# Output projection of a recurrence in three fp16 products instead of one fp32 product

**Profiler page.** How to read it: one execution, slowest core, us unless ns; L and a number is a source line. 1 busy time by engine, 2 the same in 40 slices (tenths; PEclk the granted TensorE clock), 3 DMA queues, 4 the chain that set the end, 5 groups by cost and what they waited for, 6 DMA issues and landing times.

```text
span 525.6 us, 11660 instructions
## 1 busy us (share of the span) xinstructions
PE 394.8 (75%) x3037; PEld 274.5 (52%) x3037; DVE 337.3 (64%) x806; ACT 281.6 (54%) x616; POOL 288.4 (55%) x320
## 2 busy tenths in 40 slices
PE   0434443858699998989898998989898989886632
PEld 0223321323466675766676676767676766653321
DVE  6878887666465665656474656656474746456895
ACT  0645544542546556564747475665647474844342
POOL 4443777877224727282645446372827454567872
PEclk9999997786799999999999999999999999996875
DMA  5836311332211111111111111111111110005437
GB/s 148 254 107 137 68 52 51 107 109 77 51 28 29 45 37 37 42 34 42 36 41 33 47 28 47 37 37 42 37 42 32 44 37 26 22 22 170 160 110 214
DMA packets 49853, 35.77 MB, mean 68 GB/s; under 512 B 6729, under 2 KB 45266, under 8 KB 49794
## 3 DMA queue, kind: packets, MB, share of 16 engines
q1 hardware_dynamic: 44834, 24.77, 17.6%
q0 software_dynamic: 4960, 10.27, 6.4%
HBM read 16.87 MB, written 18.14 MB: 67 GB/s over the span
## 4 chain that ended last, share of the span: by engine, by line
PE 53%; POOL 17%; issue 14%; ACT 6%; DVE 6%; DMA 1%; SPq 1%; ACTq 0%; POOLq 0%; DVEq 0%
PE y_ps L1169 15%; POOL slots L405 12%; PE state_ps L1100 9%; PE h_ps L1159 4%; PE h_ps L1161 3%; PE h_ps L1160 3%; PE turn_ps L1142 3%; ACT L504 2%; DVE stats L674 2%; PE misc_ps L1043 2%; PE misc_ps L1045 2%; PE misc_ps L1044 2%; PE misc_ps L1108 2%; PE misc_ps L1079 1%; ACT h_act L542 1%
## 5 line engine op out<-in xcount | busy, mean ns | idle before, releaser
L419 POOL DMA_INDIRECT mixed<-silu,slot x91 | 89.5, 984 | 154.7 <-DVE silu L931 142.1
L1169 PE MATMUL y_ps<-w_sb,h_act 128*128 x728 | 101.5, 282 | 7.2 <-ACT h_act L542 7.2
L1169 PEld LDWEIGHTS y_ps<-w_sb,h_act 128*128 128x128 f32 x728 | 88.4, 192 | 10.5 <-issue 8.7
L921 DVE SCALAR_TENSOR_TENSOR mix<-y_ps,slot,ya 128x128 f32<-128x128 f32 x91 | 31.9, 350 | 86.1 <-ACT ya L547 86.1
L405 POOL DMA_INDIRECT slots<-row,place_u x64 | 66.3, 1035 | 27.7 <-issue 19.2
L542 ACT ACTIVATE h_act<-h_ps 128x512 f32<-128x512 f32 x91 | 54.4, 598 | 48.4 <-PE h_ps L1161 48.2
L481 ACT ACTIVATE proj<-misc_ps 128x448 f32<-128x448 f32 x64 | 34.7, 542 | 76.4 <-PE misc_ps L1079 74.8
L1100 PE MATMUL state_ps<-kv,tri 128*128 128x512 f32 x120 | 68.3, 652 | 7.1 <-DVE qs L862 5.8
L1159 PE MATMUL h_ps<-slot_t,w_hi 128*128 128x128 f16 x364 | 71.4, 221 | 2.8 <-issue 1.6
L1160 PE MATMUL h_ps<-slot_t,w_hi 128*128 128x128 f16 x364 | 70.7, 219 | 0.0
L1161 PE MATMUL h_ps<-slot_t,w_lo 128*128 128x128 f16 x364 | 70.7, 219 | 0.0
(11 more groups left out here) (269 smaller groups left out, 790.5 us busy)
## 6 DMA issues: line engine op xcount, KB each, us to landing
slot<-slots SPq DMA_DIRECT2D x91, 65.5 KB, 1.9
xs<-in_L_attn_inputs_dram SPq DMA_DIRECT2D x32, 128.0 KB, 2.6
out_dram<-xs SPq DMA_DIRECT2D x32, 128.0 KB, 2.0
slots<-pad SPq DMA_DIRECT2D x55, 65.5 KB
back<-mixed SPq DMA_DIRECT2D x7, 256.0 KB, 3.0
mixed<-silu,slot POOLq DMA_INDIRECT x91, 2.3
w_raw<-in_L_ffn_w_dram SPq DMA_DIRECT2D x1, 1024.0 KB, 7.3
w_sb<-in_L_ffn_w_dram SPq DMA_DIRECT2D x2, 512.0 KB, 8.7
```

Of the source, the lines that this page charges most:

```text
L419: pool.indirect_dma_start(mixed[:, :], bass.IndirectOffsetOnAxis(slot[u % RING][:, TOKEN:TOKEN + 1].bitcast(U32), 0), silu[u // 2 % SILU][ ...
L1169: m = pe.matmul(y_ps[u % 2][:, i * P:(i + 1) * P], h_act[u % 3][:, (2 * i + f) * P:(2 * i + f + 1) * P], w2_sb[f][:, bass.ds(experts[u][i] ...
```

**Old kernel.**

- median of 3 runs: 526.44 us (525.65 to 527.61)
- profiled execution: its time / its span: 527.31 us / 525.6 us
- busy, share of the span: TensorE / VectorE / ScalarE / GpSimd: 75% / 64% / 54% / 55%
- granted TensorE clock, mean: 0.941 of full speed
- `out_proj`, main loop and end: 13 and 3 blocks, four fp32 products each
- 137 to 480 us: busy TensorE / VectorE / ScalarE / GpSimd: 310.9 / 203.3 / 205.6 / 173.9 of 343 us
- 480 to 527 us: the same: 22.2 / 33.9 / 15.3 / 30.3 of 47 us

**Task.**

```python
xn = layernorm(x)
q, k, v, kg = heads(xn @ Wq), heads(xn @ Wk * SCALE), heads(xn @ Wv), heads(xn @ Wg1 @ Wg2)
gate = silu(xn @ Wg + bg)
# per head and token: state = state * exp(log_sigmoid(kg) / 16) + k v^T ; o = q . state
o = layernorm_of_each_head(gla_scan(q, k, v, log_sigmoid(kg) / 16))
s = (gate * o) @ Wo                      # the output projection
g = silu(moe_top2_of_8(xn))              # experts: gelu(xn @ w1[e]) @ w2[e], weighted
return x + s * g
```

**Patch.**

`wo` is split once at the start into fp16 halves `wo_hi` and `wo_lo` by two VectorE instructions. `go_t` becomes a pair of fp16 halves: ScalarE copies the bank into the high half, VectorE subtracts it from the bank to give the low half (`low_go`, at e = 3 of a step, and in three places after the loop). `out_proj` and the next user of the bank wait for the low half. Each fp32 product becomes three fp16 products.

```diff
-        go_t = sb("go_t", [P, TOK])
+        go_t = sb("go_t", [P, 2, TOK], F16)
...
             def keep_go(m, bank):
                 wait(act, go_turned, m + 1)
                 wait(act, wo_done, m)
-                act.activation(go_t[:, :], bank[:, :], ACT.Copy).then_inc(go_t_done, 1)
+                act.activation(go_t[:, 0, :], bank[:, :], ACT.Copy).then_inc(go_high, 1)
...
                 dve.tensor_copy(wall_hi[:, :], wall[:, :]).then_inc(wprep, 1)
+                dve.tensor_copy(wo_hi[:, :], wo[:, :]).then_inc(wo_split, 1)
                 dve.wait_ge(wprep, 9)
                 dve.tensor_tensor(wall_lo[:, :], wall[:, :], wall_hi[:, :], ALU.subtract).then_inc(split_done, 1)
+                dve.wait_ge(wo_split, 1)
+                dve.tensor_tensor(wo_lo[:, :], wo[:, :], wo_hi[:, :], ALU.subtract).then_inc(wo_split, 1)
...
+            def low_go(m, bank):
+                wait(dve, go_high, m + 1)
+                wait(dve, wo_done, m)
+                dve.tensor_tensor(go_t[:, 1, :], bank[:, :], go_t[:, 0, :], ALU.subtract).then_inc(go_t_done, 1)
+
...
                     if 1 <= k and e == 1:
                         log_gate(k)
+                    if 2 <= k and e == 3:
+                        low_go(k - 2, misc_ps[0])
                     if e == 3:
                         gate_silu(k)
...
                 sum_keys(FAR, i)
+            low_go(FAR - 1, turn_ps)
             add_cross(FAR, misc_ps[1])
...
                 sum_keys(FAR + 1, i)
+            low_go(FAR, turn_ps)
             add_cross(FAR + 1, y_ps[1])
...
-            for b in range(6, blocks):
+            for b in range(6, 9):
+                add_back(b)
+            low_go(FAR + 1, turn_ps)
+            for b in range(9, blocks):
                 add_back(b)
...
             def out_proj(m, bank):
                 wait(pe, go_t_done, m + 1)
+                wait(pe, wo_split, 2)
...
-                    i = pe.matmul(bank[:, c], go_t[:, c], wo[:, :], start=True, stop=True)
+                    i = three(bank[:, c], go_t[:, 0, c], go_t[:, 1, c], wo_hi[:, :], wo_lo[:, :])
                 i.then_inc(wo_done, 1)
```

More of the change, by code:

```diff
@@ L86, in gla_moe_kernel @@
         w2_sb = [sb(f"w2_sb{f}", [P, EXPERTS * P]) for f in range(FH)]
-        wo = sb("wo", [P, P])
+        wo_hi, wo_lo = sb("wo_hi", [P, P], F16), sb("wo_lo", [P, P], F16)
         ident = sb("ident", [P, P])
@@ L110, in gla_moe_kernel @@
             w1_raw = eb("w1_raw", [P, EXPERTS, 256])
-            wall = eb("wall", [P, CW])
+            wall, wo = eb("wall", [P, CW]), eb("wo", [P, P])
             wg1_in, wg2_in, router_in = eb("wg1_in", [P, 16]), eb("wg2_in", [16, KW]), eb("router_in", [EXPERTS, P])
@@ L164, in gla_moe_kernel @@
             sem("consts"), sem("pad_made"), sem("tokens_made"), sem("w1_high"), sem("w1_split"))
-        wprep, wprep_pe, split_done, bg_split = sem("wprep"), sem("wprep_pe"), sem("split_done"), sem("bg_split")
+        wprep, wprep_pe, split_done, bg_split, wo_split = sem("wprep"), sem("wprep_pe"), sem("split_done"), sem("bg_split"), sem("wo_split")
         bias_ready = sem("bias_ready")
@@ L187, in gla_moe_kernel @@
         gate_t_done, gate_done, o_n_done, go_done = sem("gate_t_done"), sem("gate_done"), sem("o_n_done"), sem("go_done")
-        go_turned, go_t_done, wo_done, attn_done = sem("go_turned"), sem("go_t_done"), sem("wo_done"), sem("attn_done")
+        go_turned, go_high, go_t_done, wo_done, attn_done = sem("go_turned"), sem("go_high"), sem("go_t_done"), sem("wo_done"), sem("attn_done")
         slot_loaded = [sem(f"slot_loaded{i}") for i in range(RING)]
```

**Predicted.** TensorE paces the kernel from 137 to 480 us, but the gelu wait limits the projection's place; after 489 us VectorE works almost without a gap. Sum: 526.4 + 1.2 + 2.1 + 0.2 - 0.5 = 529.4 us, range 526.8 to 531.5.

**Effect.** The kernel needs nearly the same time, 0.35% more.

The changed kernel takes 528.86 us (median of 17 runs) against 526.64 us for the kernel before (17 runs beside them). The ratio is 1.0035 with a 95% interval of 1.0025 to 1.0046: 1.8 us slower, 1.3 to 2.4 us. The medians themselves lie 2.2 us apart; what follows goes by the ratios.

What follows compares the result with a forecast made beforehand.

Steps and rivals of the forecast that it cites:

- The projection's 3.8 us: Output projection, 137 to 480 us: 0.29 us saved thirteen times falls into the gelu wait; 0 to 0.5 us gained.
- In a step the pass delays the addition of the cross part: VectorE's added pass moves the addition back about 0.5 us, the fourth input projection about 0.1 us; 12 steps, 1.2 us.
- The same 0.1 us in the step after those eleven: The delay of about 0.1 us per step, counted alike in each of 12 steps.
- Three low halves of 0.69 us are 2.1 us there: After 489 us VectorE works almost without a gap; three added passes cost 2.1 us, not all swallowed by its 1.36 us gap.
- The split of the weight, 0.2 us: At the kernel's start, splitting the weight adds perhaps 0.2 us.
- The way to the other side, 524.5 us: Steps' gelu wait not binding, projection's 3.8 us comes through, VectorE's passes hide: about 524.5 us; faster by over 0.5%: 0.05.

**Why the prediction was right, and where its sum was not.**

The prediction said 529.4 us, 3.0 us slower, because VectorE's new pass costs time and the shorter projection saves next to none; 528.86 us was measured, slower by 1.8 us (1.3 to 2.4 us) than the kernel before beside it. The direction is right, and both reasons in the main; the size isn't, and the closeness of the two times is in part luck: errors in the terms cancelled, and the kernel before took 526.64 us beside the change where the sum started from 526.44 us. The main cause is shown: with VectorE's passes taken out and the twelve fp16 products kept, the kernel took 525.37 us, a ratio of 0.9982 to the kernel before where the full change has 1.0035, so the passes cost 2.8 us (1.8 to 3.8 us) and turn a gain of 0.9 us into a loss of 1.8 us.

- *The projection's 3.8 us would fall into TensorE's wait for the gelu (between an expert's first product, the up product, and its second, the down product), leaving 0 to 0.5 us.* Right that little comes through, and that the gelu sets the pace there: in the step read, the down product behind it starts 4.95 or 4.96 us after the first table load with four fp32 products, twelve fp16 products or four fp16 products in the projection. Wrong in where the time goes: in the changed kernel the wait for the gelu got shorter (7.2 to 6.3 us), and the pause ahead of the up product before it grew from 1.6 to 5.5 us. Why TensorE pauses there stays open; the profile names no cause. With the projection cut further, to a single fp16 product per tile (0.22 in place of 0.96 us, 9.6 us in 13 steps), the kernel took 0.9995 of the time before (0.9977 to 1.0014), and these two waits together grew by 7.6 us, in part at a clock that had fallen to half (last section); six steps in which it stayed at full took 28.69 us in the mean where the kernel before took 28.67 us. The size may have been a little low: the twelve products without VectorE's pass gained 0.9 us (0.2 to 1.7 us), the four products 0.3 us (-0.7 to 1.2 us). The Trainium skill, page "FP8 and Floating Point Precision", section "TensorE Precision Notes", counts four passes through the array for a true fp32 product; the trace agrees, 0.24 us for an fp32 product and 0.056 us for an fp16 one. By that count three fp16 products in place of an fp32 one save a quarter, an estimate; the rows have 0.29 of 0.96 us.
- *In a step the pass delays the addition of the cross part (the share of earlier tokens, which VectorE adds) by about 0.5 us and with it the fourth input projection by about 0.1 us, in each of 12 steps.* Right in mechanism. In the eleven steps of the main loop that are full of expert products it comes to 1.17 us, about the size that was said, but by an average: in the step near 304 us, from which the 0.1 us was read, the addition came 0.2 us later and the projection 0.03 us, and nothing was lost; in others the step grew by 0.15 to 0.29 us. In one of these the addition came 0.39 us later with the pass than without it, the projection and the rest of the step 0.29 us. With the pass moved behind the addition the kernel took 526.09 us, a ratio of 0.9998 where the pass ahead of it (in the steps only) has 1.0017, and the eleven steps 313.92 us in place of 314.60 us. So in these profiles a good half of the price is that of standing ahead of the addition; where the rest comes from isn't shown.
- *The same 0.1 us in the step after those eleven* was too small. Behind the pass that step has no expert products left that could hide a delay: TensorE waited 1.89 us for the addition there, the addition came 0.60 us later than without the pass, and so did the projection. With the eleven steps' 1.17 us that makes 1.8 us; the kernel with passes in the steps only took 1.8 us (0.7 to 2.9 us) more than the one without any.
- *"Three low halves of 0.69 us are 2.1 us there"*, for VectorE's passes for the last three blocks, after the loop: the term that was too large. With the low half made after the loop alone the kernel took 525.93 us, 0.5 us more than with none, and leaving just these three out of the change saved 0.9 us (527.59 us); each difference is uncertain by about 1 us. The passes do lie on VectorE's chain, and its last addition started 2.03 us later. But the queue of the 28 stores waited for VectorE 2.3 us in all while issuing before and 2.9 us after, and ended only 1.55 us later. The rest is not separated: the same stretch also holds a change of TensorE's clock, below.
- *The split of the weight, 0.2 us*: no run measures it. The stretch before the eleven steps varies by 2 us between profiles, whatever the change.
- *The way to the other side, 524.5 us*: that sum doesn't follow from its terms. With 3.8 us gained and all passes hidden it is 522.6 us.

So the sum had errors both ways: the steps cost 1.2 + 0.6 us where 1.2 us was counted, the passes after the loop 0.5 to 0.9 us where 2.1 us was counted, and the projection gained 0.9 us where 0.5 us was. Measured that way the sum is 1.4 to 1.8 us; the kernels differ by 1.8 us.

**What to carry to other kernels.**

Look at what stands behind an instruction before pricing a shorter one: work that ends in front of a wait on another engine gives its time to the wait, even on the engine that is busiest. Where a split into halves moves work to a second engine, see whether the new pass can stand behind the instruction of that engine that others wait for. Here a pass of the same size, moved there, gave back 1.0 us (0.1 to 1.9 us); it read another tile, and a true low half would hold its bank longer. And price a stage without cover by itself: one step with no expert products behind the pass lost the pass's 0.60 us in full, and eleven steps with them lost 1.17 us together.

**What the runs showed of the hardware.**

TensorE's clock took part of the delay and gave part of it back. Ahead of the end of the loop it fell to half at about 477.2 us in the kernel after, 0.2 us behind the start of an input projection for which TensorE had waited 1.89 us, and at about 477.7 us in the kernel before, 2.1 us behind the start of the same projection. That cost the kernel after 0.48 us in this projection (windows below). After the loop the kernel ran VectorE 1.93 us behind before, until the state products of the next-to-last block; then 0.83 us. In the kernel before, the windows show (us, busy of TensorE, weight loads, VectorE, ScalarE, GpSimd, then granted clock, DMA share, GB/s):

```profile
476.00:478.00 2.00, 2.00 (x17) 1.36 (x16) 0.93 (x2) 1.55 (x4) 1.03 (x2) 0.93 0.18 55
...
486.00:487.00 1.00, 1.00 (x2) 0.48 (x3) 0.06 (x1) 0.97 (x4) 1.00 (x1) 0.50 1.06 397
487.00:488.00 1.00, 1.00 (x3) 0.48 (x2) 0.00 (x0) 0.36 (x1) 1.00 (x3) 0.52 1.03 397
```

and in the kernel after:

```profile
476.00:478.00 2.00, 0.98 (x3) 0.27 (x3) 0.97 (x3) 0.63 (x1) 1.39 (x3) 0.79 0.11 33
...
486.00:487.00 1.00, 1.00 (x3) 0.34 (x1) 0.42 (x1) 0.00 (x0) 1.00 (x2) 0.50 1.03 379
487.00:488.00 1.00, 1.00 (x10) 0.67 (x10) 0.96 (x2) 0.21 (x1) 1.00 (x2) 0.79 1.05 387
```

From 486 us on the granted clock was at half in both, the level of 1.2 GHz, TensorE was busy throughout, and within the same microsecond it began to rise to the full 2.4 GHz. The pair of records of one state product that started at 485.87 us before took 2.07 us; the one that started 1.78 us later, at 487.65 us, took 1.12 us. So in this pair of profiles 1.1 us of the delay came back through a clock that rose at nearly the same time in both, and not at the same instruction.

With a single fp16 product per tile the granted clock fell to half in four of the ten full steps behind the first, each time 5 to 6 us behind the first table load of the step; in the one that begins at 309.84 us TensorE had just waited 0.73 and 0.89 us around an up product. The kernel before has these two waits too, at 0.33 and 0.62 us in the like step, and its clock stayed at full there.

The table load took 1.28 us, and the exponential that needed it started 1.30 us after it had started (timeline of the kernel after, ScalarE):

```profile
479.00 0.63 ACT L520 ACTIVATE gate_t<-proj 128x512 f32<-128x512 f32 x1
479.64 1.28 ACT L504 ACT_TABLE_LOAD   x1
480.94 0.38 ACT L488 ACTIVATE e_neg<-misc_ps 128x256 f32<-128x256 f32 x1
```

The Trainium skill, page "ScalarE: Activation LUTs", section "What ACT_TABLE_LOAD costs", gives about 1283 ns for the load and about 1380 ns more for draining the engine; the first agrees with the 1.28 us here, the second doesn't show in these rows, neither ahead of the load (479.63 to 479.64 us) nor behind it, and the measurement decides.
